# New instruction lists for an attention layer gated by an FFN, with the last row sums and three output products moved, and weight splitting given to GpSimd

### Which function is being tuned?

```python
xn = _layernorm(x, axis=-1)                      # x: (4, 1024, 128)
k = jnp.einsum('ihd,bpd->biph', W_K, xn)         # 16 heads of 64; q and v likewise
scores = jnp.einsum('biph,biqh->biqp', k, q)
mask = jnp.tril(jnp.ones((S, S), dtype=x.dtype))
scores_masked = jnp.tril(scores) - 10000000000.0 * (1.0 - mask)
attn = jax.nn.softmax(scores_masked / np.sqrt(d_head), axis=-1)
z = jnp.einsum('biph,biqp->biqh', v, attn)
out = jnp.einsum('df,bqf->bqd', W_O, z_flat)
h = jax.nn.relu(jnp.einsum('bsh,hi->bsi', xn, W1) + b1)
g = _silu(jnp.einsum('bsi,ih->bsh', h, W2) + b2)
x = x + out * g
```

### Which lines change?

All five lists are set anew. On VectorE the statistics of the second half of the tokens (MO.2, MO.3, VA.1) come before the first half is normalised (NB.0); on TensorE four dummies stand ahead of X.0 and one after X.1. At the end of TensorE's list L.5, L.6 and the last pair's row sums (LL) come ahead of the last pair's PV, and O.0 to O.2 ahead of PV.6. GpSimd now makes both parts of the weights' chunks three and four (numbers 2 and 3), where ScalarE made the `hi` and VectorE the `lo`. Its multiply Z.4 stands after A.7.3.

```diff
 "pe":
-  "D.0 X.0 D.1 D.2 D.3 D.4 X.1 KH K.0.0 Q.0 W1.1 B.0.0 B.0.1 W1.3 K.1.1 K.0.1 W1.0 V.0.2 B.0.2 B.0.3 K.2.0 W1.2",
+  "D.0 D.1 D.2 D.3 X.0 X.1 D.4 KH K.0.0 Q.0 K.0.1 W1.3 W1.0 B.0.0 B.0.1 Q.1 K.1.0 W1.2 W1.1 V.0.0 B.0.2 B.0.3",
...
-  "PV.5.4 PV.5.5 S.7.0 S.7.1 S.7.2 PV.6.0 PV.6.1 PV.6.2 PV.6.3 PV.6.4 PV.6.5 L.5 L.6 S.7.3 S.7.4 S.7.5 PV.7.0",
-  "PV.7.1 PV.7.2 PV.7.3 PV.7.4 PV.7.5 LL.0 LL.1 O.0 O.1 O.2 O.3 O.4 O.5 O.6 LO.0 LO.1",
+  "PV.5.1 PV.5.2 PV.5.3 PV.5.4 PV.5.5 L.5 S.7.0 S.7.1 S.7.2 S.7.3 S.7.4 S.7.5 O.0 O.1 O.2 L.6 PV.6.0 PV.6.1",
+  "PV.6.2 PV.6.3 PV.6.4 LL.0 PV.6.5 LL.1 PV.7.0 PV.7.1 PV.7.2 PV.7.3 PV.7.4 PV.7.5 O.3 O.4 O.5 O.6 LO.0 LO.1",
 "act":
-  "DV.0 NN.0 DV.1 X.0 NN.1 W1S X.1 WS.0 K.0.0 Q.0 W1.1 WS.1 W1.3 K.1.1 K.0.1 W1.0 V.0.2 WS.2 K.2.0 W1.2 V.0.0",
+  "DV.0 DV.1 NN.0 NN.1 X.0 X.1 W1S K.0.0 WS.0 Q.0 K.0.1 W1.3 W1.0 WS.1 K.1.0 Q.1 W1.2 W1.1 V.0.0 K.1.1 V.0.2",
...
 "dve":
-  "MO.0 MO.1 VA.0 NA.0 NB.0 MO.2 MO.3 VA.1 NA.1 NB.1 X.0 X.1 K.0.0 Q.0 B.0.0 B.0.1 K.1.1 W1S K.0.1 B.0.2 B.0.3",
+  "MO.0 MO.1 MO.2 VA.0 MO.3 NA.0 VA.1 NB.0 NA.1 NB.1 X.0 X.1 W1S K.0.0 Q.0 K.0.1 B.0.0 B.0.1 K.1.0 Q.1 B.0.2",
...
-  "B.7.4 M.6.1 RR.4 M.6.2 B.7.5 M.6.3 M.6.4 T.7 M.6.5 M.7.0 M.7.1 M.7.2 M.7.3 RR.5 RR.6 M.7.4 M.7.5 G LL.0 LZ.0",
-  "LL.1 LZ.1 LP LO.0 LO.1",
+  "M.6.2 M.6.3 B.7.5 T.7 M.6.4 M.6.5 M.7.0 M.7.1 RR.4 M.7.2 M.7.3 M.7.4 RR.5 RR.6 M.7.5 G LL.0 LL.1 LZ.0 LZ.1",
+  "LP LO.0 LO.1",
 "pool":
-  "NP.0 FH FL NP.1 W1S WS.0 WS.1 A.0.1 A.0.2 A.0.3 A.0.4 A.0.5 A.1.1 A.1.2 A.1.3 A.1.4 A.1.5 A.2.1 A.2.2 A.2.3",
-  "A.2.4 A.2.5 A.3.1 A.3.2 A.3.3 A.3.4 A.3.5 Z.0 A.4.1 A.4.2 A.4.3 A.4.4 A.4.5 Z.1 A.5.1 A.5.2 A.5.3 A.5.4 Z.2",
-  "A.5.5 A.6.1 A.6.2 Z.3 A.6.3 A.6.4 A.6.5 Z.4 A.7.1 A.7.2 A.7.3 Z.5 Z.6",
+  "NP.0 NP.1 FH FL W1S WS.0 WS.1 WH.2 WS.2 A.0.1 A.0.2 A.0.3 A.0.4 A.0.5 WH.3 WS.3 A.1.1 A.1.2 A.1.3 A.1.4",
+  "A.1.5 A.2.1 A.2.2 A.2.3 A.2.4 A.2.5 A.3.1 A.3.2 A.3.3 A.3.4 A.3.5 Z.0 A.4.1 A.4.2 A.4.3 A.4.4 A.4.5 Z.1",
+  "A.5.1 A.5.2 A.5.3 Z.2 A.5.4 A.5.5 A.6.1 Z.3 A.6.2 A.6.3 A.6.4 A.6.5 A.7.1 A.7.2 A.7.3 Z.4 Z.5 Z.6",
 "sp":
-  "RA.0 RB.0 RA.1 RC.0 RB.1 RA.2 RC.1 RA.3 RB.2 RB.3 RC.2 RA.4 RC.3 RB.4 RC.4 RA.5 RA.6 RB.5 RC.5 RB.6 RC.6",
+  "RA.0 RA.1 RB.0 RC.0 RB.1 RA.2 RB.2 RC.1 RC.2 RA.3 RA.4 RB.3 RC.3 RB.4 RA.5 RC.4 RA.6 RB.5 RB.6 RC.5 RC.6",

+                if e[0] == "WH":
+                    pool.wait_ge(w_in[e[1]], 16)
+                    nc.gpsimd.tensor_copy(w_hi[:, e[1]], w_raw[:, e[1]]).then_inc(w_hi_done[e[1]], 1)
                 if e[0] == "WS":
                     split_w(e[1])
...
         def _(dve):
-            def split_w(r):
-                dve.wait_ge(w_hi_done[r], 1)
-                nc.vector.tensor_tensor(w_lo[:, r], w_raw[:, r], w_hi[:, r].bitcast(F32), ALU.subtract)\
-                    .then_inc(w_lo_done[r], 1)
...
-                if e[0] == "WS":
-                    split_w(e[1])
```

### What did one profiled run look like?

How to read it: one execution, slowest core, us unless ns; L and a number is a source line. 1 busy time by engine, 2 the same in 40 slices (tenths; PEclk the granted TensorE clock), 3 DMA queues, 4 the chain that set the end, 5 groups by cost and what they waited for, 6 DMA issues and landing times.

```text
span 149.5 us, 3190 instructions; the slowest of 8 cores (148.8 to 149.5 us)
## 1 busy us (share of the span) xinstructions
PE 143.3 (96%) x1146; PEld 99.2 (66%) x1146; DVE 107.1 (72%) x285; ACT 98.9 (66%) x187; POOL 89.1 (60%) x89
## 2 busy tenths in 40 slices
PE   6799999999999999999999999999999999999990
PEld 4566665587756866774777886676847865688450
DVE  1869897658996786899789668977465822059983
ACT  3287899988786786688659886679877786250000
POOL 7465100004919099699638469996599999895220
PEclk9999999999999999999999999999999999999998
DMA  4898000000000000000002000200004020002102
GB/s 132 227 305 262 31 7 0 2 0 0 0 4 0 0 4 0 1 0 5 2 2 71 4 0 1 71 4 0 4 7 126 15 75 0 0 8 71 70 2 70
DMA packets 5371, 5.93 MB, mean 40 GB/s; under 512 B 2412, under 2 KB 3436, under 8 KB 5356
## 3 DMA queue, kind: packets, MB, share of 16 engines
q1 hardware_dynamic: 5068, 5.47, 12.5%
q10 hardware_dynamic: 288, 0.26, 0.5%
HBM read 5.41 MB, written 0.29 MB: 38 GB/s over the span
## 4 chain that ended last, share of the span: by engine, by line
PE 92%; DVE 3%; DMA 2%; issue 1%; ACT 0%; DVEq 0%
PE pair L633 25%; PE z_ps L649 21%; PE pair L608 10%; PE pair L494 5%; PE pair L509 4%; PE pair L499 4%; PE pair L671 4%; PE pair L574 3%; PE pair L575 2%; PE pair L576 2%; PE pair L659 2%; PE pair L595 2%; DMA tokens<-x 2%; PE z_ps L515 1%; PE pair L649 1%; PE pair L538 1%
## 5 line engine op out<-in xcount | busy, mean ns | idle before, releaser
L472 POOL TENSOR_TENSOR acc<-acc,prob 128x768 f32<-128x768 f32 (+5 forms) x44 | 52.1, 1183 | 12.7 <-DVE prob L936 8.3
L788 ACT ACTIVATE prob<-pair 128x896 f32<-128x896 f32 (+4 forms) x48 | 37.0, 812 | 13.6 <-PE pair L633 13.0
L649 PE MATMUL z_ps<-prob,vals 128*64 128x384 f32 (+7 forms) x248 | 34.1, 408 | 0.0
L649 PEld LDWEIGHTS z_ps<-prob,vals 128*64 128x64 f32 x248 | 15.6, 136 | 13.2 <-issue 10.0
L911 DVE CUSTOM_DVE_ANT_0 pair<-pair,consts_sb,part_max 128x256 f32<-128x256 f32 (+1 forms) x32 | 18.5, 623 | 7.0 <-PE pair L608 6.6
L911 DVE CUSTOM_DVE_ANT_0 pair<-pair,consts_sb 128x256 f32<-128x256 f32 (+1 forms) x32 | 17.1, 583 | 8.1 <-PE pair L608 7.9
L936 DVE SCALAR_TENSOR_TENSOR prob<-prob,seen_ps 128x128 f32<-128x128 f32 (+1 forms) x56 | 14.8, 294 | 11.3 <-ACT prob L788 11.3
L918 DVE TENSOR_REDUCE part_max<-pair 128x2 f32<-128x1024 f32 x16 | 19.1, 1221 | 4.1 <-PE pair L608 4.0
L709 ACT ACTIVATE less_max<-turned 4x128 fp32r<-4x128 f32 x64 | 19.7, 307 | 3.4 <-DVE turned L980 2.5
L633 PE MATMUL pair<-q_hi,k_lo 64*128 64x448 f32 (+7 forms) x128 | 20.7, 311 | 0.0
L465 POOL COPY acc<-prob 128x128 f32<-128x128 f32 x8 | 2.3, 291 | 30.7 <-DVE prob L936 30.5
(11 more groups left out here) (102 smaller groups left out, 230.9 us busy)
## 6 DMA issues: line engine op xcount, KB each, us to landing
tokens<-recip_rows SPq DMA_DIRECT2D x14, 128.0 KB, 3.2
early<-wqkv SPq DMA_DIRECT2D x3, 384.0 KB, 9.4
wo_sb<-wo SPq DMA_DIRECT2D x1, 512.0 KB, 8.5
tokens<-x ACTq DMA_DIRECT2D x2, 128.0 KB, 3.4
tokens<-x SPq DMA_DIRECT2D x2, 128.0 KB, 3.2
early<-w SPq DMA_DIRECT2D x1, 256.0 KB, 4.3
early<-wqkv SPq DMA_DIRECT2D x1, 256.0 KB, 5.4
w_sb<-w SPq DMA_DIRECT2D x1, 256.0 KB, 8.3
```

What stands on the lines that cost most here:

```text
L472: nc.gpsimd.tensor_tensor(a[:, :, q0:OWN], a[:, :, q0:OWN], prob[:, slot % RING, :, col:col + queries_of(j)], ALU.add)\
L649: last = mm(bank[lo_half(h), to:to + q1 - q0], vals[:, HOME[p // 2], j, (p % 2) * P + h * DH:(p % 2) * P + (h + 1) * DH], prob[:, (p * NS ...
L788: nc.scalar.activation(prob[:, slot % RING, :, 0:width], pair_of(e)[:, :, 0:width], ACT.Exp)\
```

### How fast was the old version?

| | before |
|---|---|
| time, median of 3 runs | 151.42 us (151.25 to 151.54) |
| the profiled execution's own time | 151.34 us |
| its span, slowest core | 149.5 us (cores: 148.8 to 149.5) |
| TensorE (PE) busy | 143.3 us, 96% |
| VectorE (DVE) busy | 107.1 us, 72% |
| ScalarE (ACT) busy | 98.9 us, 66% |
| GpSimd (POOL) busy | 89.1 us, 60% |
| chain that ended last | PE 92%, DVE 3%, DMA 2%, issue 1% |
| granted TensorE clock, mean of a core | 0.995 to 1.0 |

### Faster or slower?

Change in run time: +0.25%.

The changed kernel takes 151.76 us (median of 13 runs) against 151.35 us before (13 runs): ratio 1.0025, 95% interval 1.0015 to 1.0036. It is slower by about 0.4 us, small but beyond the uncertainty. Two of the changed kernel's runs took 172 us, with two cores at a granted clock of 0.83, and the ratio leaves them out. The profiled execution took 151.76 us, with a span of 149.9 us on its slowest core (149.5 before).

The account below looks back on a forecast made before the run. The prediction took TensorE to bound the kernel, busy 143.3 of 149.5 us. With 0.6 us won in the head less 0.2 lost in the tail, 151.42 becomes 151.0 us, range 150.3 to 151.7.

Parts of the forecast that it names:

- 0.6 us won in the head: Head: first query projection ends about 0.8 us earlier; FFN's low weights and later first maxima take some back, leaving 0.6.
- 0.2 us lost in the end: Tail: the sixth pair's sums come about 0.9 us later, the gate waits behind them, and 0.2 us are lost.
- the middle has nothing to give: Between the first 12 us and 132 us: TensorE busy, waits 92% TensorE, so no time can be won there.
- a slack of 0.48 us: Tail: last normalising ends at 143.68 us, final additions start at 144.16; the prediction said this slack goes.
- the 0.8 us that were forecast: Head: the first query projection was to end about 0.8 us earlier, before what later steps take back.
- The weights on GpSimd cost nothing, as forecast: Middle: GpSimd's two new casts and two subtractions, some 6 us, were to fall into its idle stretch.
- the strongest way to slower: Gate chain over 1 us later and new waits in the middle eat the head's gain: 151.9 us; slower had chance 0.18.

### Why was the prediction wrong?

The forecast was 151.0 us (150.3 to 151.7), faster, from 0.6 us won in the head less 0.2 us lost in the end. The measured time is 151.76 us against 151.35, slower.

**The main cause is the middle of TensorE's list, which the prediction left out** with the sentence that TensorE is busy 143.3 of 149.5 us, so the middle has nothing to give: the new order there was put at nothing. That is the step that failed. A list with no waits left can still lose. Between the start of the FFN's second product and the last pair's scores the changed list takes 0.32 us longer (99.38 against 99.06 us, with the old head and end around it; that kernel took 159.90 us because its end waited, but the waits begin behind this stretch). In that stretch TensorE alternates between maxima and scores (64*128 of the array), projections (128*128), products with the values (128*64) and row sums (128*32). Counted from the FFN's second product to the end, the list changes the form 52 times before and 54 times after; with the old head and end around the new middle both extra ones are in this stretch. Four extra changes alone, put into the kernel before where nothing waited, cost 0.66 us from that product to the last output product and 0.51% of the time (0.33 to 0.68%): 0.165 us for a change. Two such changes are 0.33 us.

That this is what the 0.32 us are is argued from the price and the count. The count is by the part of the array; one that also takes the FFN's second product and the last row sums for kinds of their own gives six more changes, and at this price these would cost 1.0 us, which wasn't measured. An estimate from the two traces points the same way: for each entry of the list, the time to the next entry's start less the shortest such time of its kind. In sum, entries beside a change take 0.33 us more than before, and all others 0.07 less. The changes don't all cost the same, the small waits in that stretch also differ, and the two changes weren't taken out of the changed list one by one. They can't simply be taken out: with one slot of value products moved from between a maximum and a projection to its own kind, the time rose to 152.52 us, since the projection then waited 1.0 us for VectorE to free a bank.

**The end: 0.2 us lost, right in size by luck and wrong in mechanism.** The new end alone in the kernel before made the stretch from the FFN's second product to the last output product 0.14 us longer. The prediction's reason was that the sixth pair's sums and the gate behind them come later and use up a slack of 0.48 us. The gate's first step did start 1.0 us later on the slowest cores (134.68 against 133.69 us), but the chain ended 0.62 us before the final additions, which wait for TensorE. The loss is in TensorE's order. The six score slots of the last pair now follow each other, and the fifth starts only 0.15 us after ScalarE's exponential has freed the banks that it shares with the second; this costs 0.16 us, which value products between them had hidden. But the six together take no longer than before (5.04 against 5.06 us), as they are one group instead of two; the output products, now two groups, take 0.20 us more, the two row sums, now apart, 0.14 more, and the value products and the last row sums 0.14 less. Which of these is the 0.14 us stays open.

**The head: 0.6 us were forecast, and the core that counts got none.** The prediction had the second half's statistics done first and dummy products fill the wait ahead of the first transposes. In 24 cores of three profiled kernels with the new head, the FFN's second product starts 18.50 to 20.23 us after the first statistics; in 56 cores of seven kernels with the old head, 19.35 to 20.11 us. At its best (18.50 us) it wins the 0.8 us that were forecast and a little more. Two things stand against it. First, it asks for the third part of the tokens 0.79 us after the first statistics began, the old one 2.44 us after, when it had landed on all but one of the 56 cores. On core 0 of the changed kernel it was had only after 2.49 us, and the first half's normalising waited with it. Second, six more dummy products (D.1 to D.3, two each) stand ahead of the first transposes, and they do more than fill the wait: on six of the 24 cores the transposes start 0.6 to 1.4 us after the last tile of the first half is ready, because TensorE is still in the dummies, most of which start 0.43 us apart there and not 0.22. Among the six is the slowest core of one of the three kernels. On the 56 cores with the old head it is 0.16 us at most. Over all these cores the median start of that product is 0.34 us earlier (22.82 against 23.16); on the slowest core of each execution it is on average 0.1 us earlier (23.41 against 23.52, from three and seven executions), and in the two executions compared above 0.17 us later (23.55 against 23.38). The metric is the slowest core of eight, and the gain is mostly on cores that don't set it.

The forecast read the rows of one core, which can't show this; the same rows of all eight would have shown the first landing alone spread from 3.3 to 4.2 us. The Trainium skill, DMA: Bandwidth & Descriptors, Latency and other measured facts, gives 0.2 us on average and 2 us at high load for an access to HBM. A third part that comes between 0.8 and 2.5 us after the first statistics is a spread of that size; what causes it, no run here shows.

**The weights on GpSimd cost nothing, as forecast**: alone in the kernel before, ratio 0.9999 (0.9985 to 1.0013).

**Sum.** 0.32 us in the middle and 0.14 us in the end make 0.46; from the FFN's second product to the last output product 0.44 us were measured (121.77 against 121.33). On the slowest cores of the two profiled executions the span rises by 0.43 us: 0.17 in the head and 0.38 behind it, less 0.12 after the last output product has begun. The time rose by 0.4 us (ratio 1.0025, interval 1.0015 to 1.0036). The range ended at 151.7 and missed by 0.06 us, but the sign missed too: the strongest way to slower that was named (a gate chain later by over 1 us, new waits in the middle) isn't the one that happened.

### What carries over to other kernels?

When TensorE has no waits left, its list is a cost of its own: count how often neighbouring products change the part of the array they use (the 64*128, 128*64 in the rows), price a change from the starts around one, and set that against the waits a product placed between two others hides. A hidden wait doesn't show among TensorE's waits; it showed here where the product behind a filler started within about 0.05 us of the bank's release. And where the time is that of the slowest of eight cores, a step moved ahead of a load should be judged by the latest landing among the cores, not by the median one. A dummy product put ahead of real work is a delay on every core where the work is ready first: compare the time when its operands are ready with its start, on all cores.

### What did the runs show of the hardware?

- A change of the part of the array that TensorE's products use (64*128 to 128*64 and back) cost 0.165 us between ready products (four changes, 0.66 us); between maxima and scores, which both use 64*128, the rows show no such step.
- TensorE's first dummy products, of 256 columns, start 0.43 us apart and later ones 0.22 us apart, at a granted clock of 1.00 throughout. Of the fifteen steps between the first sixteen, 5 to 13 were 0.43 us in the 24 cores with the new head, so the same list reached its first transposes at 6.49 us on one core and 8.04 us on another of one execution (some of it waiting for tokens).
- The third of the four 128 KB loads of tokens, the second on SyncE's queue, let VectorE's third pair of statistics start at 4.18 us on one core of the changed kernel and only at 5.80 us on another, in the same execution.
- Once both kernels' heads are through, the cores differ by little: from the FFN's second product to the last output product the cores with no wait at the end agree within 0.12 us in both kernels. That made differences of 0.15 us readable in single profiled executions, where ten timed runs gave an interval of 0.8%.
